# A macaron transformer layer with routed experts: low halves of the weights by VectorE alone, 79 tiles per loop, expert results laid out as token, choice, feature

### Which function is being tuned?

```python
x = x + 0.5 * ffn(layernorm(x));  x = x + attn(layernorm(x));  x = x + 0.5 * ffn(layernorm(x))

def ffn(x):                      # 16 experts, top 4 of them for each token
    logits = x @ router_weight.T + router_bias
    top_val, top_idx = top_k(logits, 4);  top_val = softmax(top_val)
    gate, up = split(x @ gate_up_proj[e] + gate_up_bias[e])    # 256 -> 2 x 256
    h = (clip(up, -7, 7) + 1) * min(gate, 7) * sigmoid(1.702 * gate)
    return sum over the 4 chosen e of top_val * (h @ down_proj[e] + down_bias[e])
```

### Which lines change?

All 16 low halves are made by VectorE in one operation each, `raw * scale - high`; ScalarE's in-place scaling and GpSimd's subtractions are gone. Two of the operations stand ahead of the positions, the others between the one-hot pairs, one every four pairs. The loops run 79 tiles; arrays, index lists and TensorE's one-hot products keep 80 columns. `y_dram` has its four rows of one token side by side, so a partition's read-back is one run of 4 KB instead of four of 1 KB; the arithmetic of the scatter indices follows.

```diff
+RUN = TILES
 TILES = -(-TILES // (2 * UNROLL)) * (2 * UNROLL)
-LO_AT = SUMS_AT + 3
+LO_EVERY = 4
-POOL_E = [WB - 1] * (NG - 1) + [WB]
-    y_v = y_dram[0:TOP_K * TOKENS, :].rearrange("(k i p) d -> p k i d", k=TOP_K, p=P)
+    y_v = y_dram[0:TOP_K * TOKENS, :].rearrange("(i p k) d -> p i (k d)", k=TOP_K, p=P)
...
-                for j in range(TILES):
+                for j in range(RUN):
...
-                    sp.dma_start(buf[i % ring], y_v[:, :, i, :]).then_inc(ffn[f]["y_back"][i % ring], 16)
+                    sp.dma_start(buf[i % ring].rearrange("p k d -> p (k d)"), y_v[:, i, :]).then_inc(ffn[f]["y_back"][i % ring], 16)
...
-            def weights_lo(g):
-
-                for e in range(g * WB, g * WB + POOL_E[g]):
-                    pool.wait_ge(w_scaled, sum(POOL_E[:g]) + e % WB + 1)
-                    nc.gpsimd.tensor_tensor(w16[:, e, WE:2 * WE], raw_places[e], w16[:, e, 0:WE],
-                                            ALU.subtract).then_inc(w_lo, 1)
...
+                    if e >= STEP_E:
+                        act.wait_ge(w_lo, e - STEP_E + 1)
                     nc.scalar.activation(w16[:, e, 0:WE], raw_places[e], ACT.Copy,
                                          scale=wscale[:, e:e + 1]).then_inc(w_hi, 1)
-                    if e % WB < POOL_E[g]:
-                        act.wait_ge(w_hi, e + 1)
-                        nc.scalar.activation(raw_places[e], raw_places[e], ACT.Copy,
-                                             scale=wscale[:, e:e + 1]).then_inc(w_scaled, 1)
...
-            def weights_lo(g):
-
-                e = (g + 1) * WB - 1
+            def weights_lo(e):
+
                 dve.wait_ge(w_hi, e + 1)
                 V.scalar_tensor_tensor(w16[:, e, WE:2 * WE], raw_places[e], wscale[:, e:e + 1], w16[:, e, 0:WE],
-                                       ALU.mult, ALU.subtract).then_inc(w_lo_dve, 1)
+                                       ALU.mult, ALU.subtract).then_inc(w_lo, 1)
...
                     scales(1)
-                    weights_lo(0)
+                    for e in range(STEP_E):
+                        weights_lo(e)
...
                     if first and n == BATCH2_AT:
                         scales(2)
-                        weights_lo(1)
...
-                    if first and n == LO_AT:
-                        weights_lo(2)
+                    if first and n % LO_EVERY == STEP_E and n // LO_EVERY + STEP_E < EXPERTS:
+                        weights_lo(n // LO_EVERY + STEP_E)
...
-                step(V.tensor_scalar(ksum, codes[:, 1, :], 0.0, float(TOKENS), ALU.is_gt, ALU.mult))
+                step(V.tensor_scalar(ksum, codes[:, 0, :], 0.0, float(1 - TOP_K), ALU.is_gt, ALU.mult))
...
-                step(V.tensor_tensor(ppres, ppres, csum, ALU.add))
+                step(V.scalar_tensor_tensor(ppres, csum, float(TOP_K), ppres, ALU.mult, ALU.add))
```

More of the change, by code:

```diff
@@ L64 @@
 SUMS_AT = GRAMS_AT + GRAMS // 4
-LO_AT = SUMS_AT + 3
+LO_EVERY = 4
 BEFORE_STORES = (4, 7, 10, 13)
-POOL_E = [WB - 1] * (NG - 1) + [WB]
-POOL_ALL = sum(POOL_E)
 STEP_E = 2
@@ L267, in macaron_kernel @@
             sem, ("table_set", "bias_split", "bias_stored", "bias_rows", "ones_set"))
-        w_grams, w_diag, w_sums, w_scales, w_hi, w_scaled, w_lo, w_lo_dve = map(
-            sem, ("w_grams", "w_diag", "w_sums", "w_scales", "w_hi", "w_scaled", "w_lo", "w_lo_dve"))
+        w_grams, w_diag, w_sums, w_scales, w_hi, w_lo = map(
+            sem, ("w_grams", "w_diag", "w_sums", "w_scales", "w_hi", "w_lo"))
         x_in = [sem(f"x_in{g}") for g in range(NG)]
@@ L316, in _ @@
             sp.wait_ge(w_hi, EXPERTS)
-            sp.wait_ge(w_lo, POOL_ALL)
+            sp.wait_ge(w_lo, EXPERTS)
             sp.dma_start(win[:, :, :], w_in).then_inc(attw_in, 16)
@@ L324, in _ @@
                 for u in range(UNROLL):
-                    sp.wait_ge(ffn[f]["scattered"][u], 16 * TILES // UNROLL)
+                    sp.wait_ge(ffn[f]["scattered"][u], 16 * ((RUN - u + UNROLL - 1) // UNROLL))
                 for i in range(NT):
@@ L387, in tile_loop @@
                 pool.wait_ge(s["sidx"], 1)
-                for j in range(TILES):
-                    if j + UNROLL < TILES:
+                for j in range(RUN):
+                    if j + UNROLL < RUN:
                         gather(s, j + UNROLL)
@@ L392, in tile_loop @@
                         scatter(s, j - LATE)
-                for j in range(TILES - LATE, TILES):
+                for j in range(RUN - LATE, RUN):
                     scatter(s, j)
@@ L437, in _ @@
                         split_lo(s, g, g % XBUF)
-                    for g in range(NG):
-                        weights_lo(g)
                 pool.wait_ge(s["gidx"], 1)
@@ L545, in tile_loop @@
                 take_cols(s, 0, expert_of)
-                for j in range(TILES + 3):
-                    if j < TILES:
+                for j in range(RUN + 3):
+                    if j < RUN:
                         sigmoid(s, j)
-                    if 2 <= j < TILES + 2:
+                    if 2 <= j < RUN + 2:
                         hidden_hi(s, j - 2)
@@ L552, in tile_loop @@
                         take_y(s, j - 3)
-                    if j + 1 < TILES:
+                    if j + 1 < RUN:
                         take_cols(s, j + 1, expert_of)
@@ L788, in tile_loop @@
                 if first:
-                    pe.wait_ge(w_lo, POOL_ALL)
-                    pe.wait_ge(w_lo_dve, NG - 1)
+                    pe.wait_ge(w_lo, EXPERTS)
                     pe.wait_ge(table_set, 1)
                     pe.wait_ge(bias_rows, 32)
-                for j in range(TILES + 3):
-                    if j < TILES:
+                for j in range(RUN + 3):
+                    if j < RUN:
                         gate_up(s, j, expert_of(j))
-                    if 2 <= j < TILES + 2:
+                    if 2 <= j < RUN + 2:
                         turn_h(s, j - 2)
@@ L1151, in routing @@
                 V.tensor_scalar(gidx[:, :], csum, -1.0, 0.0, ALU.add, ALU.max).then_inc(s["gidx"], 1)
-                step(V.tensor_scalar(ksum, codes[:, 1, :], 0.0, float(TOKENS), ALU.is_gt, ALU.mult))
+                step(V.tensor_scalar(ksum, codes[:, 0, :], 0.0, float(1 - TOP_K), ALU.is_gt, ALU.mult))
                 step(V.scalar_tensor_tensor(ppres, csum, 0.0, const("spare1"), ALU.is_equal, ALU.mult))
-                for k in (2, 3):
-                    step(V.tensor_scalar(codes[:, k, :], codes[:, k, :], 0.0, float(k * TOKENS), ALU.is_gt, ALU.mult))
+                for k in (1, 2):
+                    step(V.tensor_scalar(codes[:, k, :], codes[:, k, :], 0.0, float(k + 1 - TOP_K), ALU.is_gt, ALU.mult))
+                settled()
+                step(V.tensor_tensor(ksum, ksum, codes[:, 1, :], ALU.add))
+                step(V.scalar_tensor_tensor(ppres, csum, float(TOP_K), ppres, ALU.mult, ALU.add))
                 settled()
                 step(V.tensor_tensor(ksum, ksum, codes[:, 2, :], ALU.add))
-                step(V.tensor_tensor(ppres, ppres, csum, ALU.add))
-                settled()
-                step(V.tensor_tensor(ksum, ksum, codes[:, 3, :], ALU.add))
                 settled()
@@ L1190, in tile_loop @@
             def tile_loop(s):
-                for j in range(TILES + 2):
-                    if j < TILES:
+                for j in range(RUN + 2):
+                    if j < RUN:
                         gated(s, j)
```

### What does the profiler show before the change?

The page is one execution under the profiler, slowest core; times in us unless marked ns, Lnnn a source line. Parts: engine busy times, 40 slices in busy tenths (PEclk is TensorE's granted clock), DMA queues, the critical chain, the costliest instruction groups (busy, mean ns, idle before and its releaser), DMA issues.

```text
span 791.3 us, 13358 instructions
## 1 busy us (share of the span) xinstructions
PE 583.3 (74%) x3378; PEld 360.5 (46%) x3378; DVE 562.2 (71%) x1501; ACT 349.5 (44%) x849; POOL 414.3 (52%) x407
## 2 busy tenths in 40 slices
PE   0842414799999999962889887357999999999700
PEld 0842301366565566641355545123566666665400
DVE  3789999477776777745787952984777777776566
ACT  0466560355555555541554561003555555554400
POOL 0465461577777777750221231254777777777500
PEclk9975555799999999995898887557999999999955
DMA  8690001666767666637113000006686766677378
GB/s 323 221 344 6 0 0 61 130 152 153 161 149 152 154 153 154 149 93 239 58 50 106 28 0 28 27 8 127 151 156 154 155 155 155 150 157 147 94 253 277
DMA packets 131444, 103.45 MB, mean 131 GB/s; under 512 B 93942, under 2 KB 118663, under 8 KB 131376
## 3 DMA queue, kind: packets, MB, share of 16 engines
q1 hardware_dynamic: 111664, 56.30, 27.4%
q0 software_dynamic: 15488, 42.12, 21.6%
q10 hardware_dynamic: 4224, 4.19, 1.6%
HBM read 54.26 MB, written 27.34 MB: 103 GB/s over the span
## 4 chain that ended last, share of the span: by engine, by line
PE 43%; DVE 22%; POOL 11%; issue 11%; DMA 10%; ACT 2%; SPq 1%; DVEq 0%; POOLq 0%; ACTq 0%
PE bank L760 17%; PE bank L781 9%; POOL y_dram L379 6%; POOL work L372 5%; DVE work L1121 5%; PE bank L748 4%; DVE work L1124 3%; PE bank L769 3%; DMA work<-y_dram 3%; DMA work<-work 3%; DVE X L1203 3%; DMA work<-xn_dram,gidx 2%; PE bank L658 2%; PE bank L841 2%; PE bank L852 2%
## 5 line engine op out<-in xcount | busy, mean ns | idle before, releaser
L760 PE MATMUL bank<-wexp,work 128*128 x960 | 237.4, 384 | 14.2 <-DMA work<-work 14.2
L372 POOL DMA_INDIRECT work<-xn_dram,gidx x160 | 156.5, 978 | 77.3 <-issue 46.3
L379 POOL DMA_INDIRECT y_dram<-work,sidx x160 | 160.2, 1001 | 64.9 <-issue 40.2
L1172 DVE TENSOR_SCALAR work<-bank,cols 128x256 f32<-128x256 f32 x160 | 87.0, 543 | 118.8 <-ACT work L514 115.2
L514 ACT ACTIVATE work<-bank,cols 128x256 f32<-128x256 f32 x160 | 75.7, 473 | 162.0 <-ACT cols L521 88.5
L760 PEld LDWEIGHTS bank<-wexp,work 128*128 128x128 f16 x960 | 94.3, 98 | 105.8 <-issue 22.2
L781 PE MATMUL bank<-wexp,work 128*128 x960 | 133.2, 274 | 5.4 <-DVE work L1185 5.3
L748 PE MATMUL bank<-biases,pick 128*128 128x256 bf16 (+1 forms) x320 | 106.1, 331 | 6.5 <-issue 6.5
L781 PEld LDWEIGHTS bank<-wexp,work 128*128 128x128 f16 x960 | 82.6, 97 | 31.0 <-issue 8.4
L537 ACT ACTIVATE work<-bank,cols 128x256 f32<-128x256 f32 x160 | 75.8, 474 | 24.6 <-PE bank L781 9.4
L1174 DVE SCALAR_TENSOR_TENSOR work<-bank,cols,work 128x256 f32<-128x256 f32 x160 | 77.4, 484 | 5.6
(11 more groups left out here) (161 smaller groups left out, 729.8 us busy)
## 6 DMA issues: line engine op xcount, KB each, us to landing
work<-y_dram SPq DMA_DIRECT2D x22, 512.0 KB, 5.0
wexp<-in_w_exp SPq DMA_DIRECT2D x14, 768.0 KB, 9.4
yc<-y_dram SPq DMA_DIRECT2D x10, 512.0 KB, 4.9
xn_dram<-xs ACTq DMA_DIRECT2D x8, 512.0 KB, 3.2
work<-xn_dram,gidx POOLq DMA_INDIRECT x160
work<-work SPq DMA_TRANSPOSE x160, 3.3
y_dram<-work,sidx POOLq DMA_INDIRECT x160
X<-in_x SPq DMA_DIRECT2D x4, 512.0 KB, 7.0
```

The costliest lines, as they stand in the source:

```text
L372: nc.gpsimd.indirect_dma_start(out=xg[:, j % UNROLL, :], out_offset=None, in_=xn_dram, in_offset=bass.IndirectOffsetOnAxis(ap=gidx[:, j:j ...
L379: nc.gpsimd.indirect_dma_start(out=y_dram, out_offset=bass.IndirectOffsetOnAxis(ap=sidx[:, j:j + 1], axis=0), in_=yb[:, j % UNROLL, :], in ...
L760: mm = nc.tensor.matmul(acc, xT[u][:, x, c, :], expert(w, e, c * GU, GU), start=False, stop=(c == C - 1 and (x, w) == PARTS[-1]))
L1172: V.tensor_scalar(up[:, b], gu[:, HID:GU], col(T_ULIM), col(T_UNLIM), ALU.min, ALU.max).then_inc(s["up"], 1)
```

### What were the times without the change?

| what | value |
|---|---|
| median time of 3 runs | 790.6 us (789.87 to 793.53) |
| the profiled execution's own time, and its span | 793.38 us, 791.3 us |
| first routing and weight splitting | about 43 to 136 us of the span: VectorE busy 87.47 of 93 us, TensorE 31.44, ScalarE 46.56, GpSimd 42.66; granted TensorE clock 0.56 |
| first tile loop | 136 to 345 us: TensorE busy 201.90 of 209 us, clock 0.97 |
| attention and second routing | 345 to 525 us: VectorE 123.94 and TensorE 121.47 of 180 us |
| second tile loop | 525 to 750 us: TensorE 208.59 of 225 us |
| final read-back and sums | 750 to 791 us: VectorE 26.13 of 41 us, DMA 0.82 busy at 261 GB/s |
| chain that ended last | TensorE 43%, VectorE 22%, GpSimd 11%, issue 11%, DMA 10% |

### What was expected?

VectorE was taken to pace the first routing stage and TensorE the loops. Savings of 12 (routing), 5 (loops) and 4 us (read-back) sum to 21 us, from 790.6 to 769.6 us; likeliest 769.5 us, between 762 and 778 us.

### Did it help?

The edit saved 2.7% of the run time.

The changed kernel takes 769.13 us in the median of 4 runs (766.08 to 770.74), against 790.24 us for the kernel before (788.18 to 793.53). The ratio is 0.9725, with a 95% interval of 0.9679 to 0.977. The prediction was 769.5 us.

What follows compares the result with a forecast made beforehand.

Steps and rivals of the forecast that it cites:

- The main cause: First routing stage: GpSimd's subtractions hold VectorE; moving the low halves to VectorE should shorten the stage about 12 us.
- The two terms: First routing: about 35 us of VectorE holding by 13 GpSimd subtractions goes; 13 more low halves cost VectorE 23.5 us.
- The strongest way to be wrong: First routing: VectorE waits about 1.6 us for ScalarE at 14 steps, 22 us; with slower scatters about 808 us; slower 0.02.
- The other half of it: Both loops: scattering with strides of 4 KB slows writes by 0.1 us a tile, 16 us in all.
- One tile less in each loop: Both loops: one empty tile less in each saves 2 x 2.55, about 5 us.
- The reason given: Both loops: TensorE sets the pace, at 2.55 us per tile.
- The read-back: Read-back loads: one 4 KB run for four of 1 KB saves 3 us at the end, about 1 us ahead of attention.

### Why was the prediction right?

**The main cause: VectorE was held by GpSimd, and no longer is.** In the first routing VectorE makes the list of indices that the first gather waits for, and meanwhile the weights are split into high and low halves. The forecast was that nearly each of 13 subtractions of GpSimd stretches one short VectorE operation by about 2.8 us, 35 us in all, that 13 more low halves on VectorE cost 23.5 us, and that this stage therefore loses 12 us. With the low halves moved alone the kernel took 779.13 us against 791.64, and the stage, from VectorE's first cast to the first gather, went from 89.42 to 76.33 us, 13.1 us less. The two terms can be checked apart. In the timeline before, 13 operations of VectorE, one beside each subtraction, are longer than the same operations elsewhere: twelve by 2.8 to 2.9 us and one by 0.8, together 34.8 us. And the busy time of VectorE fell by 12.07 us while its low halves rose from 5.4 to 28.95 us, so that some 35.6 us of other busy time went, nearly the same. That it was holding, and not a wait in the program, was shown by giving GpSimd 13 subtractions of the same size whose results nobody waits for: the changed kernel went from 769.13 to 803.63 us, its stage became 33.5 us longer, and one-hots (short operations that make operands for TensorE) lasted 3.08 us again instead of 0.30.

The Trainium skill, "GPSIMD Engine Reference", section "Key points", says that GpSimd shares its SBUF interfaces with VectorE and contends with VectorE instructions in a two-port performance mode or with two SBUF inputs. The traces agree as far as they go: beside a running subtraction the one-hots, small integer operations within SBUF and an addition with two inputs there were held (3.08 us instead of 0.30, 1.43 instead of 0.17, 3.49 instead of 0.69), while a reduction of 128x512 numbers took its usual 0.69 us and a copy out of PSUM 0.16 us. That a held operation stays held until GpSimd's instruction ends is read from the traces: the one of 1.43 us ended at 102.20 us, the subtraction beside it at 102.17. In which mode VectorE ran the one-hots is not shown.

**The sign of a trade of this kind.** VectorE was the engine that paced the stage, and it took over 13 operations of 1.81 us, yet the stage became shorter. GpSimd's offer was a bad one: a subtraction cost VectorE about 2.7 us of waiting (34.8 / 13), more than the 1.81 us of doing the low half itself.

**The strongest way to be wrong did not come.** It was that VectorE and ScalarE run in lockstep, so that VectorE waits 1.6 us at each step for the high half that ScalarE makes. In the trace after, VectorE has no idle time before any low half; ScalarE waits 1.65 us for VectorE instead, because a high half is allowed two experts ahead. The other half of it, slower scattering at strides of 4 KB, did not come either: with the layout changed alone the loops of 80 tiles took 219.95 and 219.11 us, against 218.89 and 221.08 before.

**One tile less in each loop.** Forecast 5 us; with this alone the kernel took 785.02 instead of 791.64 us, a ratio of 0.9913 (0.9876 to 0.995), and loops in twelve readings from six traces were 3.27 us shorter on average, against 2.55 us of one tile. The size was right within what can be measured; the values of one kind differ by up to 2.2 us, and why the mean is above one tile stays open. The reason given, that TensorE paces the loops, was too simple. In the middle of the first loop before, from 160 to 320 us, GpSimd too has hardly any idle time but the gap before each issue of a gather (L372) or a scatter (L379):

```profile
L372 POOL DMA_INDIRECT work<-xn_dram,gidx x62 | 61.1, 986 | 18.9 <-issue 18.9
L379 POOL DMA_INDIRECT y_dram<-work,sidx x62 | 61.1, 986 | 18.9 <-issue 18.0 <-ACT work L537 0.9
```

The four times add up to 160 us, the whole stretch, and only 0.9 us of it is waiting for another engine: 2.58 us of GpSimd per tile, beside a TensorE that is busy 159.76 of the 160 us. Neither has time to spare in this view, so dropping a tile saves about one period whichever paces. Making one of them alone faster may save little; that was not tried.

**The read-back.** The forecast was that one run of 4 KB instead of four of 1 KB shortens the loads of the expert results, by 3 us at the end and 1 us ahead of attention. The layout alone gave 788.62 us against 791.64, a ratio of 0.9958 (0.993 to 0.9987). The final stretch took 36.08, 36.50 and 36.84 us in the three kernels with runs of 4 KB and 39.15, 38.35 and 39.02 without, 2.4 us less on average; the stretch from the first read-back to the second loop took 175.48, 174.98 and 174.26 against 176.06, 176.31 and 175.90 us, 1.2 us less. Together 3.6 us, where 4 were said.

**The sum.** The three parts alone gave 12.5, 6.6 and 3.0 us, 22.1 us; the whole change gave 21.1 us by its medians (790.24 to 769.13) and 23.6 us between the two profiled spans. They act in different stretches and add up, within the few us by which executions of one kernel differ. By stretches the low halves gave 13.1 us where 12 were said, the loops 6.5 for 5 and the read-back 3.6 for 4. That 769.5 us was forecast and 769.13 measured is therefore in part luck: the four executions of the changed kernel lie between 766.08 and 770.74 us.

### What carries over to other kernels?

When two engines work beside each other, look in the timeline for short operations of one that last until an operation of the other ends: the price of handing work to the second engine is then that waiting, and it can exceed doing the work. Test such a suspicion by giving the helper engine the same work with results that nobody waits for. Estimate a change with several parts by stretch, and check each part alone: here parts that act in different stretches added up to within about 1 us.

### What did the runs show of the hardware?

VectorE was held for only part of its kinds of operations: beside subtractions of GpSimd in the kernel before, a reduction of 128x1024 numbers took 1.90 us (1.86 after the change), while a scalar operation ahead of it and a cast behind it were held (3.07 us instead of 0.23, and 1.04 instead of 0.20). And VectorE can hold GpSimd as well. With 13 subtractions put back on GpSimd whose results nobody waits for, GpSimd started one at 108.32 us while VectorE was in a low half (two inputs in SBUF, until 109.86). It took 4.49 us where one alone takes 3.09, so about as much longer as the low half still ran, and the one-hot behind the low half was held after that. The low half itself, already running, took its usual 1.81 us. The three other subtractions that began during a low half took 4.43 to 4.49 us.
